# First attention of a two-block token tower: the maxima are subtracted by VectorE, and ScalarE takes one exponential of 512 columns in place of eight of 64

## The chip, the cores and the metric

The program runs on one core of a Trainium2 chip. The core has a matrix engine (TensorE, PE in the profile), VectorE (DVE), ScalarE (ACT), GpSimd (POOL) and SyncE (SP), which here does nothing but issue transfers; each engine takes its own instructions in the order in which they stand in the program, and they meet through semaphores. The metric is device microseconds of one execution; lower is better.

## What is computed

The reference embeds 64 images as 36 patches each, runs two blocks over the 2304 tokens and adds residuals. The change lies in the first attention. It works along the batch: for each patch position the 64 images are the sequence, with 8 heads of 16 features. Its scores are a content term and a position term that is shifted row by row, then a softmax:

```python
mat_ac = jnp.einsum('bhld,bhsd->bhls', q_u, k)
mat_bd = jnp.einsum('bhld,xhnd->bhln', q_v, p)
mat_bd = _rel_shift(mat_bd)
score = (mat_ac + mat_bd) * scaling
attn = jax.nn.softmax(score, axis=-1)
out = jnp.einsum('bhls,bhsd->bhld', attn, v)
```

After it come the output projection, a residual, a layer norm and another residual. The rest of the program (gated layers and a graph attention, a second attention, a layer of eight experts) starts when this part is wholly done.

## The kernel before

The function `block0` does the embedding, the first attention and the residuals after it. It works on 18 tiles of 128 tokens; a tile holds two patch positions of 64 images. Every engine runs its own list of stages through `pipeline`: in step i, a stage with lag g works on tile i - g, stages are issued in the order of the list, and the middle ten steps are a loop on the chip (two tiles in each turn, since all buffers come in pairs), the others are written out. A stage waits for semaphores that say that its input is there and that its buffer is free.

For one tile the way is: ScalarE issues the load of the patches; TensorE embeds them (line 374); VectorE adds the bias and normalises (578 to 591); TensorE turns the tile and makes queries, keys and values. The position term is then made for all 127 offsets (TensorE, line 445), copied out by ScalarE (`keep_positions`, line 473, tile `bd`), written to DRAM by SyncE (344) and read back with a slanted address so that it arrives shifted as tile `bs` (351): this round trip through DRAM is the shift of the reference. SyncE's list is two stages, in this order:

```python
pipeline(sp, [(shift_back, 3), (store, 6)], TILES, *LOOP)
```

`shift_back` waits for `bd`, issues the write, waits until it has landed, and issues two reads. `store` (357) waits for the finished tile `h2` of three tiles earlier and issues two writes of it. So the write of `bd` of a tile stands in SyncE's queue behind the store of an older tile, and that behind the reads of the tile before.

VectorE's stage `scores` (634) adds `bs` to the content term and leaves the sum in `s1`; `maxima` (640) finds the negated maximum of each head, `less`. ScalarE's `exponentials` (480) takes eight exponentials of 64 columns, one for each head, because each head has its own maximum, which goes in as the activation's bias; the last one signals `exp_done`. TensorE turns the result (`turn_probs`, 393), ScalarE copies it (487), TensorE multiplies with the values and a column of ones (`attend`, 407), VectorE inverts the sums and divides (614, 619), TensorE turns (`turn_o`, 435), ScalarE copies (517), TensorE projects (452), VectorE adds bias and residual (645, 650), takes the statistics (652 to 657), GpSimd makes the inverse root (538), VectorE normalises (602) and adds (608, tile `h2`), and SyncE stores.

VectorE's order within a step matters here. From one `scores` to the next it runs: `normalise` (591) and `bias_out` (645) of the step, then `maxima` (640), `first_residual` (650 to 657), `reciprocals` and `divide` (614, 619), `normalise2` (602), `values` (628), `embedded` (578 to 586), `second_residual` (608), and again `scores`.

TensorE's order within a step is keys, queries, attend, embed, content, turn_x, positions, turn_o, turn_probs, values, project_out; `embed` waits for `att_biased` (line 645), since it shares a PSUM bank with the projection. GpSimd has two inverse roots and one product (`kb`, line 555) in each step.

Of the kernel before, what the change touches and what calls it, by code (L numbers as in the profile page):

```python
# [24 lines left out]
ALU = mybir.AluOpType  # L25
ACT = mybir.ActivationFunctionType
X = mybir.AxisListType.X

P = 128
IMAGES, POSITIONS = 64, 36  # L30
CHUNKS = 6
HEADS, HD = 8, 16
# [60 lines left out]
def pipeline(eng, stages, tiles, loop_from, loop_to):  # L93


    last = tiles + max(lag for _, lag in stages)

    def step(u, c):
        for stage, lag in stages:
            t = Tile(u, c, lag, tiles)  # L100
            if t.live:
                stage(t)

    for i in range(2 * loop_from):
        step(i // 2, i % 2)
    with eng.Fori(loop_from, loop_to) as u:
        step(u, 0)
        step(u, 1)
    for i in range(2 * loop_to, last):
        step(i // 2, i % 2)  # L110
# [15 lines left out]
def over(ap, axis, count, shape):  # L126

    return ap.unsqueeze(axis).broadcast_to(shape)


def tower(nc, patches, weights, weights1, columns, rows, b2_rows, W1, W2, zeros, empty, out,
          bd_dram, hs_dram, sorted_dram):
    with ExitStack() as ctx:
# [59 lines left out]
        with ExitStack() as ctx0:  # L193
            block0(nc, ctx0, part_sem, banks, bank01, W, col, row, w, w1, cols, bias_rows, patches, weights, weights1,
                   columns, rows, weights_in, weights1_in, stored, bd_dram, hs_dram, zeros, pads_zero, image_masks)
# [14 lines left out]
def block0(nc, ctx, sem, banks, bank01, W, col, row, w, w1, cols, bias_rows, patches, weights, weights1,  # L210
# [4 lines left out]
    def pair(name, shape, dt=F32):  # L215
        return [sb(f"{name}{i}", shape, dt) for i in range(2)]
# [25 lines left out]
    s1 = pair("s1", [P, HEADS, IMAGES])  # L242
    less = pair("less", [P, HEADS])
    ex = pair("ex", [P, HEADS * IMAGES])
# [41 lines left out]
    ac_done = sem("ac_done")  # L286
    scores_added = sem("scores_added")
    max_found = sem("max_found")
    exp_done = sem("exp_done")
    pT_done = sem("pT_done")  # L290
    pT_copied = sem("pT_copied")
# [23 lines left out]
    }  # L315
    AT = {user: bank for name, bank in (("bank2", banks[2]), ("bank3", banks[3]), ("bank6", banks[5][:, 0, :]), ("bank7", banks[5][:, 1, :]))
          for user, _, _ in USERS[name]}

    def done(eng, sem_, t):

        eng.wait_ge(sem_, t.n + 1)

    def reused(eng, sem_, t):

        after(eng, sem_, t.n - 1)
# [134 lines left out]
    def _(act):  # L460
# [13 lines left out]
                                 ACT.Identity).then_inc(bd_copied, 1)  # L474

        def exponentials(t):
            done(act, max_found, t)
            reused(act, pT_done, t)
            for h in range(HEADS):
                e = nc.scalar.activation(ex[t.par][:, h * IMAGES:(h + 1) * IMAGES], s1[t.par][:, h, :], ACT.Exp,  # L480
                                         bias=less[t.par][:, h:h + 1])
            e.then_inc(exp_done, 1)

        def copy_probs(t):
            done(act, pT_done, t)
# [27 lines left out]
        def copy_o(t):  # L513
# [3 lines left out]
            nc.scalar.activation(oT[t.par][:, :], AT["o"][:, 0:P], ACT.Identity, bias=col("bv0")).then_inc(oT_copied, 1)  # L517

        pipeline(act, [(load_patches, 0), (copy_positions, 2), (exponentials, 5), (copy_x, 2), (keep_positions, 3),
                       (copy_o, 6), (copy_probs, 5), (copy_keys, 2), (queries(qv, bias_v, bd_done, qv_copied), 2),  # L520
                       (queries(qu, bias_u, ac_done, qu_copied), 2)], TILES, *LOOP)
# [39 lines left out]
    def _(dve):  # L561
# [76 lines left out]
        def maxima(t):  # L638
            done(dve, scores_added, t)
            nc.vector.tensor_reduce(less[t.par][:, :], s1[t.par][:, :, :], X, ALU.max, negate=True)\  # L640
              .then_inc(max_found, 1)

        def bias_out(t):
            done(dve, proj_done, t)
            nc.vector.tensor_tensor(att[t.par][:, :], AT["out"][:, 0:P], row("out_b"), ALU.add).then_inc(att_biased, 1)

        def first_residual(t):
# [8 lines left out]
            after(dve, rstd2_done, t.n - 1)  # L656
            nc.vector.tensor_scalar(ve2[t.par][:, :], mv2[t.par][:, 1:2], EPS, None, ALU.add).then_inc(ve2_done, 1)  # L657

        pipeline(dve, [(maxima, 4), (first_residual, 6), (reciprocals, 5), (divide, 5), (normalise2, 6), (values, 3),
                       (embedded, 0), (second_residual, 6), (scores, 3), (normalise, 0),  # L660
                       (bias_out, 5)], TILES, *LOOP)


# [880 lines left out]
```

## Time and profile before

| | |
|---|---|
| median of 3 runs | 517.02 us (515.9 to 517.76) |
| the profiled execution | 516.81 us |
| its span in the trace | 514.7 us |
| its mean granted TensorE clock | 0.865 of full speed |
| busy in the span: PE, DVE, ACT, POOL | 394.4, 312.8, 299.7, 172.1 us |
| first and last `scores` (line 634) | start at 24.98 and 146.21 us |
| last add of `block0` (line 608) | starts at 158.05 us |

The span holds three parts: `block0` until about 161 us, the second block until about 410 us, and the experts. The rows below are of two views. In the timeline a row gives the start in us, the duration in us, the engine, the line of the kernel, the operation, what it writes and reads, shapes, and how many instructions were merged into the row; in square brackets stands how long the engine was idle before, and what ended that. SPq and ACTq are the queues that issue transfers. In the groups of instructions a row gives line, engine, operation, operands, shapes and count, then busy us and mean ns of one, then the idle time before them and what ended it.

### The profile page before, as it was taken

The numbers are of one execution on the slowest core, as the hardware profiler recorded it, in microseconds if no ns is written. First come the engines' busy times: TensorE is split into PE (matmuls) and PEld (weight loads), VectorE is DVE, ScalarE is ACT, GpSimd is POOL, SyncE is SP. The second block draws the span as 40 slices with busy tenths as digits, with TensorE's granted clock in tenths as the row PEclk, the third lists the DMA queues.
The fourth block names the chain that finished last, engine by engine and source line by source line (L and its number), as shares of the span: only waits on it lengthen the run. The fifth ranks groups of instructions, "written<-read, shape, count | busy, mean of one in ns | idle before, by whom it ended". The sixth has DMA issues, their size and how long they took to land. (4 is left out here: it accounts for less than half of the span.)

```text
span 514.7 us, 12165 instructions
## 1 busy us (share of the span) xinstructions
PE 394.4 (77%) x2998; PEld 314.3 (61%) x2999; DVE 312.8 (61%) x1132; ACT 299.7 (58%) x994; POOL 172.1 (33%) x270
## 2 busy tenths in 40 slices
PE   4795999999761588999889889889998410099991
PEld 4564767666441466777677677677776310099991
DVE  2344676676663466798888888888875350035551
ACT  1463767777640245788777778778787200067770
POOL 1241323323211122343343343434332037524452
PEclk9977999999955556899999999999999655589996
DMA  5564665655412970000000000000000002223330
GB/s 175 194 219 118 189 189 178 185 173 153 135 35 63 371 297 7 4 15 11 15 15 9 9 17 9 9 17 9 9 18 20 13 29 89 77 69 94 101 88 26
DMA packets 45520, 44.44 MB, mean 86 GB/s; under 512 B 22840, under 2 KB 39052, under 8 KB 45040
## 3 DMA queue, kind: packets, MB, share of 16 engines
q1 hardware_dynamic: 40448, 31.33, 20.3%
q10 hardware_dynamic: 2592, 7.08, 4.3%
q0 software_dynamic: 2448, 5.65, 3.4%
q8 instruction: 14, 0.23, 0.2%
q14 instruction: 18, 0.15, 0.1%
HBM read 27.05 MB, written 17.90 MB: 87 GB/s over the span
## 5 line engine op out<-in xcount | busy, mean ns | idle before, releaser
L800 POOL TENSOR_TENSOR rstd<-ve,pow_col 108x1 f32<-108x1 f32 x66 | 37.0, 561 | 120.6 <-DVE ve L1054 120.6
L480 ACT ACTIVATE ex<-s,less 128x64 f32<-128x64 f32 x144 | 36.3, 336 | 17.8 <-DVE less L640 16.6
L967 ACT ACTIVATE ex<-bank,less 108x108 f32<-108x108 f32 x176 | 44.4, 361 | 0.4 <-DVE less L1180 0.4
L374 PE MATMUL bank<-w,patch 128*128 128x128 f32 x216 | 31.9, 303 | 11.2 <-DMA patch<-patches 5.6
L976 ACT ACTIVATE relu<-bank,cols 128x108 f32<-128x108 f32 x44 | 15.4, 350 | 40.8 <-PE bank L842 40.8
L903 PE MATMUL bank<-v,pT 108*108 108x68 f32 x352 | 36.4, 257 | 0.7 <-ACT pT L992 0.7
L1275 POOL DMA_INDIRECT out<-res,to x25 | 24.0, 959 | 38.3 <-DVE res L1452 36.1
L1363 ACT ACTIVATE hT<-bank,first_w 128x128 f32<-128x128 f32 x100 | 28.5, 368 | 13.9 <-PE bank L1324 13.9
L903 PEld LDWEIGHTS bank<-v,pT 108*108 108x108 f32 x352 | 35.3, 176 | 0.9 <-ACT pT L992 0.9
L374 PEld LDWEIGHTS bank<-w,patch 128*128 128x128 f32 x216 | 28.6, 212 | 11.7 <-issue 5.9
L634 DVE TENSOR_TENSOR s<-bank,bs 128x512 f32<-128x512 f32 x18 | 12.5, 692 | 36.1 <-DMA bs<-bd_dram 36.0
L1317 PE MATMUL bank<-w,nt 128*128 128x128 f32 x25 | 7.5, 301 | 34.9 <-DMA nt<-sorted_dram 34.9
L1356 ACT ACTIVATE t2T<-bank,cols 128x128 f32<-128x128 f32 x25 | 11.6, 465 | 37.7 <-PE bank L1317 37.5
L1436 DVE COPY first_w<-W_sb 128x516 f32 x25 | 10.8, 430 | 35.9 <-ACT hT L1363 33.6
L538 POOL TENSOR_TENSOR rstd<-ve,half_pow 128x1 f32<-128x1 f32 x18 | 9.9, 548 | 67.0 <-DVE ve L657 67.0
L1324 PE MATMUL bank<-t2T,first_w 128*128 128x128 f32 x200 | 29.1, 292 | 0.1
L1268 POOL DMA_INDIRECT sorted_dram<-sent,slot x22 | 21.6, 980 | 19.3 <-issue 19.3
L1339 PE MATMUL bank<-W_sb,hT 128*128 x200 | 27.4, 280 | 0.4 <-ACT hT L1363 0.4
L1324 PEld LDWEIGHTS bank<-t2T,first_w 128*128 128x128 f32 x200 | 25.9, 202 | 2.0 <-issue 0.8
L533 POOL TENSOR_TENSOR rstd<-ve,half_pow 128x1 f32<-128x1 f32 x18 | 9.9, 551 | 49.0 <-DVE ve L586 49.0
L1317 PEld LDWEIGHTS bank<-w,nt 128*128 128x128 f32 x25 | 3.7, 149 | 35.3 <-issue 34.9
L1339 PEld LDWEIGHTS bank<-W_sb,hT 128*128 128x128 f32 x200 | 24.3, 192 | 0.8 <-issue 0.6
(202 smaller groups left out, 1200.2 us busy)
## 6 DMA issues: line engine op xcount, KB each, us to landing
bd_dram<-bd SPq DMA_DIRECT2D x18, 508.0 KB, 2.8
patch<-patches ACTq DMA_DIRECT2D x18, 384.0 KB, 3.2
bs<-bd_dram SPq DMA_DIRECT2D x36, 128.0 KB, 3.1
sorted_dram<-empty SPq DMA_DIRECT2D x1, 3225.0 KB, 15.3
W_sb<-W SPq DMA_DIRECT2D x1, 2064.0 KB, 18.4
W_sb<-W SPq DMA_DIRECT2D x1, 2048.0 KB, 22.1
rest<-sorted_dram SPq DMA_DIRECT2D x25, 65.0 KB, 1.8
nt<-sorted_dram SPq DMA_DIRECT2D x25, 64.0 KB
```

Source lines behind the costliest of these rows:

```text
L374: mm = nc.tensor.matmul(AT["embed"][:, 0:P], patch[t.par][:, c * P:(c + 1) * P], W("tok", c * P, (c + 1) * P), start=(c == 0), stop=(c == ...
L480: e = nc.scalar.activation(ex[t.par][:, h * IMAGES:(h + 1) * IMAGES], s1[t.par][:, h, :], ACT.Exp, bias=less[t.par][:, h:h + 1])
L634: nc.vector.tensor_tensor(s1[t.par][:, :, :].rearrange("p (b h) j -> p b (h j)", b=2), AC[:, :, 0:HALF * IMAGES], bs[t.par][:, :].rearrang ...
L800: nc.gpsimd.tensor_tensor(rstd[t.par][:, :], ve[t.par][:, :], pow_col[0:G, :], ALU.pow)\
L903: mm = nc.tensor.matmul(T[0:G, b, at:at + FOUR], pT[t.par][:, h, :], v17[t.par][:, b * HALF:(b + 1) * HALF, :].rearrange("p h d -> p (h d) ...
L967: e = nc.scalar.activation(ex[t.par][:, h, :], S[0:G, h // HALF, (h % HALF) * G:(h % HALF + 1) * G], ACT.Exp, bias=less[t.par][:, h:h + 1])
L976: nc.scalar.activation(relu[t.par][:, :], at[:, 0:G], ACT.Relu, bias=col(f"tb{k}"))
L1268: pool.indirect_dma_start(out=sorted_dram, out_offset=bass.IndirectOffsetOnAxis(ap=slot[0:rows, g:g + 1], axis=0), in_=sent[0:rows, g, :], ...
L1275: pool.indirect_dma_start(out=out, out_offset=bass.IndirectOffsetOnAxis(ap=to[t.par][:, 0:1], axis=0), in_=res[t.par][:, :], in_offset=Non ...
L1324: mm = nc.tensor.matmul(HT[t.par][:, c * P:(c + 1) * P], first_w[t.par][:, c * P:(c + 1) * P], tT[t.par][:, :], start=True, stop=True)
L1339: mm = nc.tensor.matmul(YB[t.par][:, 0:P], hT[t.par][:, c * P:(c + 1) * P], W2_sb[:, bass.ds(e * FF + c * P, P)], start=(c == 0), stop=(c ...
L1363: g = nc.scalar.activation(hT[t.par][:, c * P:(c + 1) * P], HT[t.par][:, c * P:(c + 1) * P], ACT.Gelu_apprx_tanh, bias=first_w[t.par][:, F ...
```

## The change

VectorE gets a stage `centre` behind `maxima`: one addition over 128 x 512 elements, in place on `s1`, whose second operand is `less` with each of its eight columns read 64 times. It waits for `max_found` and signals a new semaphore, `centred`. ScalarE's `exponentials` waits for `centred` in place of `max_found`, and takes one exponential of 512 columns without a bias operand. Nothing else differs; the other engines' lists are as before.

```diff
@@ block0, semaphores
     max_found = sem("max_found")
+    centred = sem("centred")
     exp_done = sem("exp_done")
@@ block0, ScalarE
         def exponentials(t):
-            done(act, max_found, t)
+            done(act, centred, t)
             reused(act, pT_done, t)
-            for h in range(HEADS):
-                e = nc.scalar.activation(ex[t.par][:, h * IMAGES:(h + 1) * IMAGES], s1[t.par][:, h, :], ACT.Exp,
-                                         bias=less[t.par][:, h:h + 1])
-            e.then_inc(exp_done, 1)
+            nc.scalar.activation(ex[t.par][:, :], s1[t.par][:, :, :].rearrange("p h j -> p (h j)"), ACT.Exp)\
+              .then_inc(exp_done, 1)
@@ block0, VectorE
+        def centre(t):
+            done(dve, max_found, t)
+            nc.vector.tensor_tensor(s1[t.par][:, :, :], s1[t.par][:, :, :],
+                                    over(less[t.par][:, :], 2, IMAGES, [P, HEADS, IMAGES]), ALU.add).then_inc(centred, 1)
+
-        pipeline(dve, [(maxima, 4), (first_residual, 6), ...
+        pipeline(dve, [(maxima, 4), (centre, 4), (first_residual, 6), ...
```

VectorE's list in the loop on the chip, from one `scores` (the sum into `s`) to the inversion of the sums (`rs`). Before:

```order
L634 TENSOR_TENSOR s<-bank,bs 128x512
L591 TENSOR_SCALAR xn<-h,mv,rstd 128x128
L645 TENSOR_TENSOR att<-bank,bias_rows 128x128
L640 TENSOR_REDUCE less<-s 128x8
L650 ISA
L650 TENSOR_TENSOR h<-h,att 128x128
L652 BN_STATS st<-h 128x6
L654 BN_AGGR mv<-st 128x2
L657 TENSOR_SCALAR ve<-mv 128x1
L614 RECIPROCAL rs<-bank 128x8
```

The same place in VectorE's list now:

```order
L633 TENSOR_TENSOR s<-bank,bs 128x512
L590 TENSOR_SCALAR xn<-h,mv,rstd 128x128
L649 TENSOR_TENSOR att<-bank,bias_rows 128x128
L639 TENSOR_REDUCE less<-s 128x8
L644 TENSOR_TENSOR s<-s,less 128x512
L654 ISA
L654 TENSOR_TENSOR h<-h,att 128x128
L656 BN_STATS st<-h 128x6
L658 BN_AGGR mv<-st 128x2
L661 TENSOR_SCALAR ve<-mv 128x1
L613 RECIPROCAL rs<-bank 128x8
```

The addition (L644) stands between the maxima and the residual of an older tile; everything from the residual to the next `scores` is behind it.

ScalarE's list over one step, from the load of the patches to the next one's queries. Before:

```order
L463 DMA patch<-patches 128x768
L480 ACTIVATE ex<-s,less 128x64 x8
L493 ACTIVATE xT<-bank 128x256
L473 ACTIVATE bd<-bank 128x1016
L487 ACTIVATE pT<-bank 128x512
L511 ACTIVATE kS<-bank,cols 128x128
```

The same place in ScalarE's list now:

```order
L464 DMA patch<-patches 128x768
L480 ACTIVATE ex<-s 128x512
L492 ACTIVATE xT<-bank 128x256
L474 ACTIVATE bd<-bank 128x1016
L486 ACTIVATE pT<-bank 128x512
L510 ACTIVATE kS<-bank,cols 128x128
```

Eight instructions became one at the same place; the copies behind it are in the same order.

## Rows read from the trace of the kernel before

**Rows 1.** Groups by line and shape, 0 to 215 us: operations of the change and nearest.

```profile
L480 ACT ACTIVATE ex<-s,less 128x64 f32<-128x64 f32 x144 | 36.3, 336 | 17.8 <-DVE less L640 16.6 <-issue 1.1
...
L487 ACT ACTIVATE pT<-bank 128x512 f32<-128x512 f32 x18 | 10.7, 596 | 1.8 <-PE bank L393 1.7
```

**Rows 2.** Timeline of TensorE in the loop: two embeddings, and one projection.

```profile
101.11 1.61 PE L374 MATMUL bank<-w,patch 128*128 128x128 f32 x12
...
106.16 0.48 PE L452 MATMUL bank<-w,oT 128*128 128x128 f32 x2 [0.39 <-ACT oT L517]
...
114.89 1.61 PE L374 MATMUL bank<-w,patch 128*128 128x128 f32 x12
```

**Rows 3.** Timeline of ScalarE in the loop: what follows the exponentials.

```profile
110.85 0.38 ACT L493 ACTIVATE xT<-bank 128x256 f32<-128x256 f32 x1 [0.20 <-PE bank L399]
111.86 1.02 ACT L473 ACTIVATE bd<-bank 128x1016 f32<-128x1016 f32 x1 [0.63 <-PE bank L445]
```

**Rows 4.** Timeline of SyncE's queue: one round of an even tile, one odd write.

```profile
92.65 0.52 SPq L344 DMA_DIRECT2D bd_dram<-bd  x1
95.50 1.31 SPq L351 DMA_DIRECT2D bs<-bd_dram  x2
...
105.02 1.25 SPq L357 DMA_DIRECT2D hs_dram<-h  x2
106.38 0.52 SPq L344 DMA_DIRECT2D bd_dram<-bd  x1
...
113.14 0.32 SPq L344 DMA_DIRECT2D bd_dram<-bd  x1
```

**Rows 5.** Timeline of VectorE in the same round.

```profile
99.21 0.69 DVE L634 TENSOR_TENSOR s<-bank,bs 128x512 f32<-128x512 f32 x1 [1.67 <-DMA bs<-bd_dram]
...
100.07 0.28 DVE L645 TENSOR_TENSOR att<-bank,bias_rows 128x128 f32<-128x128 f32 x1
100.43 0.69 DVE L640 TENSOR_REDUCE less<-s 128x8 f32<-128x512 f32 x1
101.03 0.28 DVE L650 TENSOR_TENSOR h<-h,att 128x128 f32 x1
...
104.53 0.29 DVE L608 TENSOR_TENSOR h<-h,nrm 128x128 f32<-128x128 f32 x1
105.77 0.69 DVE L634 TENSOR_TENSOR s<-bank,bs 128x512 f32<-128x512 f32 x1 [0.95 <-DMA bs<-bd_dram]
```

**Rows 6.** Timeline of VectorE, early: an addition-like product of two SBUF operands, one repeated.

```profile
11.04 0.68 DVE L596 TENSOR_TENSOR pb<-pos_p,in_half 128x508 f32<-128x508 f32 x1
```

**Rows 7.** Timeline of SyncE's queue: first and last write of the even rounds.

```profile
50.85 0.33 SPq L344 DMA_DIRECT2D bd_dram<-bd  x1
...
133.08 1.29 SPq L344 DMA_DIRECT2D bd_dram<-bd  x1
```

**Rows 8.** Timeline of GpSimd and VectorE: a product on GpSimd, and one VectorE operation beside it.

```profile
105.25 1.04 POOL L555 TENSOR_TENSOR kb<-kS,in_half 128x512 f32<-128x512 f32 x1
...
130.20 1.04 POOL L555 TENSOR_TENSOR kb<-kS,in_half 128x512 f32<-128x512 f32 x1
130.26 1.06 DVE L602 TENSOR_SCALAR nrm<-h,mv,rstd 128x128 f32<-128x128 f32 x1 [0.30 <-POOL rstd L538]
```

**Rows 9.** Timeline, all engines, of the last tile of the first attention.

```profile
147.02 0.67 DVE L640 TENSOR_REDUCE less<-s 128x8 f32<-128x512 f32 x1
...
147.72 2.02 ACT L480 ACTIVATE ex<-s,less 128x64 f32<-128x64 f32 x8 [1.84 <-DVE less L640]
...
148.85 0.29 DVE L619 TENSOR_TENSOR on<-bank,rs 128x128 f32<-128x128 f32 x1
149.19 0.18 PEld L435 LDWEIGHTS bank<-w,on 128*128 128x128 f32 x1 [1.82 <-DVE on L619]
...
149.79 1.12 PE L393 MATMUL bank<-w,ex 128*128 128x128 f32 x4
...
150.95 0.60 ACT L487 ACTIVATE pT<-bank 128x512 f32<-128x512 f32 x1 [0.87 <-PE bank L393]
```

More of the change, by code:

```diff
@@ L657, in first_residual @@
             nc.vector.tensor_scalar(ve2[t.par][:, :], mv2[t.par][:, 1:2], EPS, None, ALU.add).then_inc(ve2_done, 1)
-        pipeline(dve, [(maxima, 4), (first_residual, 6), (reciprocals, 5), (divide, 5), (normalise2, 6), (values, 3),
+        pipeline(dve, [(maxima, 4), (centre, 4), (first_residual, 6), (reciprocals, 5), (divide, 5), (normalise2, 6), (values, 3),
                        (embedded, 0), (second_residual, 6), (scores, 3), (normalise, 0),
```

## Prediction

> **What bounds the kernel now.** I began with the groups of instructions, for what the replaced work costs: 144 exponentials of 64 columns take 0.336 us each [rows 1], eight in a row 2.02 us [rows 9]. That invites the sum 18 x 1.4 us = 25 us saved on ScalarE, so the next question is whether anything waits for ScalarE there. The timeline of the loop answers it: the copy behind the exponentials finds ScalarE idle for 0.20 us, waiting for TensorE, and the copy after that for 0.63 us [rows 3]. ScalarE has room; time given to it becomes waiting.
>
> TensorE comes next. From one embedding to the second next it takes 114.89 - 101.11 = 13.78 us for two tiles, with a wait of 0.39 us for ScalarE's copy of the heads in one of them [rows 2]. It looks nearly full, and as if it set the pace.
>
> Then VectorE, whose idle time in the loop lies ahead of `scores`, 1.67 and 0.95 us, ended by the transfer `bs` [rows 5]. This idle time looks like room for 0.7 us of new work. Whether it is depends on what starts that transfer, which is seen only in SyncE's queue. There the write of `bd` at 106.38 leaves right behind the two stores issued from 105.02 on (105.02 + 1.25 = 106.27) [rows 4], while the copy of `bd` it needs comes earlier in ScalarE's list. The store waits for `h2`, which VectorE finishes at 104.53 + 0.29 = 104.82 [rows 5]. So VectorE's own work decides when the transfer starts for which it later waits, and a loop closes. Round it once, over tiles of even number:
>
> - write of `bd` at 92.65 to issue of the read at 95.50: 2.85 us [rows 4]
> - read to the start of `scores` at 99.21: 3.71 us [rows 4, 5]
> - `scores` to the end of the add into `h2`, 104.82: 5.61 us [rows 5]
> - to the stores at 105.02: 0.20 us, and to the next write at 106.38: 1.36 us [rows 4]
>
> Together 13.73 us for two tiles, with no gap in it. That is TensorE's 13.78 within 0.05 us: two loops run at one pace, and the slower will set it. The odd tiles' loop has a little room: their write leaves 0.26 us behind the end of the copy of `bd` (111.86 + 1.02 = 112.88, write at 113.14) [rows 3, 4], so it is held by TensorE and ScalarE.
>
> **The change, part by part.** *Exponentials.* 512 columns cost ScalarE about 0.60 us by the copy of 512 columns [rows 1]; 1016 columns take 1.02 us [rows 3], so a column costs about 0.42 us / 504 = 0.83 ns, and from the 0.336 us of 64 columns I get 0.71 us as the other end. ScalarE saves 1.3 to 1.4 us a tile. In the loop this is worth nothing, since its next copy waits for TensorE [rows 3].
>
> *The addition.* VectorE has no row for it. The nearest is a product of two SBUF operands, one of them repeated, over 508 elements: 0.68 us [rows 6]. The lower end is an addition of 128 elements, 0.28 us [rows 5]; the upper end is an operation that stood beside a product on GpSimd, 1.06 us [rows 8]. A gain is excluded, since VectorE loses no instruction. It must also wait for the maxima, which the residual behind it need not: today the residual starts at 101.03, 0.60 us after the reduction's start and 0.09 before its end at 101.12 [rows 5]. With the addition it starts after 0.69 (reduction) + 0.03 (the gap at a semaphore, as ScalarE starts at 147.72 behind maxima that end at 147.69 [rows 9]) + 0.59 us (the addition's 0.68 less the same overlap of 0.09) = 1.31 us, so everything behind it shifts by about 0.71 us a tile (0.31 us at the lower end, 1.09 at the upper). Queued behind the waiting addition are the residual, the inverted sums, the division, `values`, the next embedding's bias and `h2`; ScalarE, SyncE and through them the round trip wait for these.
>
> *What the shift does in the loop.* In the even loop the 5.61 us become 6.32 and the round 14.44 us. The idle time before `scores` doesn't take it up: `scores` waits for a transfer that itself starts 0.71 us later. Even writes run from 50.85 (tile 4, which I take as unmoved) to 133.08 (tile 16) [rows 7], six rounds: 6 x 0.71 = 4.26 us. TensorE has 101.11 - (100.07 + 0.28) = 0.76 us between `bias_out` and the embedding that waits for it [rows 2, 5]; after one or two rounds this is used up and TensorE is pulled along, idle ahead of the embedding. The odd loop has the same addition in it, its stores and writes stand in the same queue, and it follows.
>
> *Beside GpSimd.* The normalisation at 130.26 takes 1.06 us and ends at 131.32, 0.08 us behind the product on GpSimd that ran from 130.20 to 131.24 [rows 8]: VectorE can be held up by that product. The addition starts about 1.95 us after `scores`, when the product is over (105.25 to 106.29, `scores` at 105.77, addition near 107.6) [rows 5, 8]. But the product now comes 0.71 us later, and the normalisation that follows an odd `scores` (105.77 + 0.61 = 106.38, just behind the product) falls into it, for 0.1 to 0.5 us by how far the odd `scores` has moved too. In the odd loop this eats its room; I book 0.1 us at the end. Page "SBUF — State Buffer", section "SBUF: two separate sides", of the Trainium skill speaks against the change here: VectorE and GpSimd share a pair of SBUF ports as an exclusive lock, and a VectorE operation with two SBUF inputs, as the addition is, can be shut out for a whole GpSimd operation. The trace agrees that the loser waits for the other's end, for the normalisation; by the rule each addition that met a product would cost up to 1 us more, 0 by the places above.
>
> *The last tile.* Nothing is behind it to refill, and one would expect the shorter exponentials to show: the maxima end at 147.69, the addition at about 148.40, the exponential at about 149.1 in place of 149.74 [rows 9]. But TensorE's list has `turn_o` of the tile before ahead of `turn_probs`. `turn_o` waits for a division that now ends at 148.85 + 0.29 + 0.71 = 149.85 and starts at about 149.90 in place of 149.19. Between it and the four turns behind it lie at least its weight load, 0.18 us, and at most today's 0.60 us, in which the turns are held by the exponential [rows 9]; with 0.32 us, my estimate nearer to the weight load, they start at 150.22 in place of 149.79 (150.08 to 150.50 with the ends). The copy at 150.95 and all behind it move by 0.43 us.
>
> *Sum.* 4.26 + 0.10 + 0.43 = 4.79 us. On the profiled execution (span 514.7 us, 516.81 with what lies around it): 521.6 us. That execution is 0.21 us below the median of the runs shown, which I leave out as noise. Everything behind the first attention starts later and is unchanged. With the ends for the addition: 6 x 0.31 = 1.9 us and next to nothing in the last tile give 518.7; 6 x 1.09 + 0.1 + 0.8 = 7.4 us give 524.2. I stay at the 508-element row, which has the same kind of operation, nearly the size and a repeated operand; the likeliest case's own range is 519.8 to 523.4.
>
> **The rivals.**
>
> *A. The idle time is real room.* If the write of `bd` were not paced by the stores, VectorE's 0.95 to 1.67 us of idle time would swallow 0.71 us, TensorE would keep its 13.78 us, and only the last tile's 0.43 us would be left: 517.2, no change that could be measured (0.3%, 1.55 us, is about what can be told from none). For it speaks that TensorE is nearly full; against it that four durations and the queue add up to the observed round with nothing left.
>
> *B. The even loop has hidden room like the odd one.* With some 0.3 us a round, 6 x 0.41 + 0.43 = 2.9 us: 519.7 and, if two rounds are swallowed whole, 518.9. For it: the sum of the round is 0.05 us short of TensorE's. Against it: the write leaves 0.11 us after the last store's issue, which leaves nowhere to hide 0.3 us.
>
> *C. Faster, by the exponentials' latency.* In the drain, where the embeddings have ended, ScalarE waits for the maxima, as at 147.72 for 1.84 us [rows 9]. From maxima to exponential's end a tile takes 0.71 + 0.61 in place of 2.02, 0.70 us less. Were this the path for the last three tiles, it would give 3 x 0.70 = 2.1 us: 514.7. It decides from the point where TensorE's turns wait for the exponential and for nothing of VectorE's. For it: the turns at 149.79 are held by the exponential now. Against it: the drain's tiles start with the round trip, and `turn_o` comes first. Page "VectorE: DVE Perf Modes", section "The TRN2 errata", of the Trainium skill would have it so for the whole loop: each instruction with an SBUF source pays a fixed latency, so one large one beats many small. The trace agrees about the price, 2.02 us against about 0.6, and not about its place on the path.
>
> **How the numbers follow.** Forecast 0.73, A 0.12, B 0.10, C 0.05. A is within 0.3%, C faster by more, the forecast slower by more; B is slower, but for 0.03 that fall under 0.3%. So slower 0.73 + 0.07 = 0.80, same 0.12 + 0.03 = 0.15, faster 0.05. The range goes from 517.4, which takes in B and cuts A in half, to 523.9, just short of the upper end; about 0.15 is left out.
>
> **What would show it.** In the trace after: `centre` 18 times at 0.65 to 0.72 us; one exponential of 0.60 to 0.71 us, 18 times; the even round of writes 14.3 to 14.6 us; the last `scores` near 150.5; TensorE idle ahead of the embedding, released by line 649, and the idle time before `scores` still there. In the last tile the turns wait for `turn_o`, not for the exponential. Wrong would be: an even round of 13.8 us (A), one of 14.1 to 14.2 (B), a last `scores` at 146.2 with the last add before 157 (C), or an addition far from 0.68 us.

## The result, and the profile after

The changed kernel takes 525.28 us in the median of four runs (522.7 to 528.41), the kernel before 516.72 us on the same chip (515.9 to 517.76): a ratio of 1.017, with a 95% interval of 1.011 to 1.023, or about 8.6 us lost. That is slower, as forecast, but above the whole forecast range (517.4 to 523.9). The profiled execution took 528.41 us, the longest of the four, 11.6 us above the profiled execution of before; its trace holds the loss in full, and the steps below are read from it.

First the operations that were changed, in the groups of instructions from 0 to 225 us, columns as in [rows 1]:

```profile
L644 DVE TENSOR_TENSOR s<-s,less 128x512 f32<-128x512 f32 x18 | 12.5, 692 | 0.6
L480 ACT ACTIVATE ex<-s 128x512 f32<-128x512 f32 x18 | 11.3, 630 | 39.1 <-DVE s L644 39.1
L375 PE MATMUL bank<-w,patch 128*128 128x128 f32 x216 | 32.1, 305 | 17.7 <-DVE att L649 11.9 <-DMA patch<-patches 5.5 <-DVE h L577 0.4
```

The addition takes 692 ns, 18 times, against the 0.68 us taken from [rows 6]. One exponential takes 630 ns against 2.02 us for eight [rows 9]. ScalarE's busy time in the whole span falls from 299.7 to 275.8 us, VectorE's rises from 312.8 to 323.8. And TensorE now waits ahead of the patch embedding for line 649, `bias_out`, 11.9 us in all, where the same line of before has 5.2: it is pulled along by VectorE, as was forecast.

What was not forecast stands in the queues. Timeline from 74 to 88 us, the queues of SyncE and ScalarE with one copy of `bd` and one embedding (the file is one line longer than before: the write is L345, the read L352, the stores L358, the patch load L464, the copy L474):

```profile
74.09 0.34 ACTq L464 DMA_DIRECT2D patch<-patches  x1
74.56 0.32 SPq L345 DMA_DIRECT2D bd_dram<-bd  x1
...
78.17 1.02 ACT L474 ACTIVATE bd<-bank 128x1016 f32<-128x1016 f32 x1 [0.76 <-PE bank L446]
79.08 1.32 SPq L352 DMA_DIRECT2D bs<-bd_dram  x2
...
81.57 0.37 ACTq L464 DMA_DIRECT2D patch<-patches  x1
82.04 0.52 SPq L345 DMA_DIRECT2D bd_dram<-bd  x1
...
84.25 2.53 PE L375 MATMUL bank<-w,patch 128*128 128x128 f32 x12 [2.49 <-DVE att L649]
...
86.91 1.31 SPq L352 DMA_DIRECT2D bs<-bd_dram  x2
```

From the write of `bd` to the issue of its read it is now 79.08 - 74.56 = 4.52 us, and for the next tile 86.91 - 82.04 = 4.87, where [rows 4] had 2.85. Each time a patch load had been issued 0.47 us ahead of the write. In the trace of before, the load follows the write at a distance, as in this piece of its timeline:

```profile
99.36 0.32 SPq L344 DMA_DIRECT2D bd_dram<-bd  x1
100.70 0.34 ACTq L463 DMA_DIRECT2D patch<-patches  x1
102.02 1.32 SPq L351 DMA_DIRECT2D bs<-bd_dram  x2
```

There the load leaves 1.34 us behind the write, and the write takes 2.66 us. In all tiles from 4 to 13 of before it leaves 1.3 to 2.2 us behind, and these writes take 2.63 to 2.87 us. What passes through the 16 transfer engines during one write is shown by the view of transfers. First after, 74.5 to 79.1 us, with the patch loads on q10 (packets, MB, share of the 16 engines):

```profile
q10 hardware_dynamic: 144, 0.39, 37.9%
```

and before, 99.4 to 102 us:

```profile
q10 hardware_dynamic: 11, 0.03, 14.1%
```

In before 0.03 MB of patches pass while the write is under way, in after the whole 0.39 MB. They take 37.9% of 4.6 us, 1.74 us of all the engines, and the write has become 1.86 us longer. The Trainium skill, page "DMA: Bandwidth & Descriptors", section "Queues, rings and completion order", says that the rows of SyncE's and ScalarE's transfers lie on the same 16 engines, which take turns between them packet by packet, and that the signal of a finished transfer lands on an engine only after all earlier writes of that engine, across its queues. The trace agrees with the first by these shares; whether the second adds to it can't be read off.

The six even rounds run from the write of tile 4 to that of tile 16:

```profile
51.82 0.33 SPq L345 DMA_DIRECT2D bd_dram<-bd  x1
...
143.32 0.58 SPq L345 DMA_DIRECT2D bd_dram<-bd  x1
```

They take 14.47, 15.75, 16.41, 14.75, 15.07 and 15.05 us: 91.5 us where before took 82.23 [rows 7] and 86.64 (six times 14.44) was forecast. So about half of the loop's loss is the forecast one. That the other half comes from writes that meet a load is what the runs without loads test.

### The profile page after: what moved, and what is told of

Same layout as the page of the kernel before. It is cut to its first block and busy times, and to the rows that moved or that the text cites. A ratio compares the mean times of both kernels' runs of the same rounds, so it can differ in the third digit from the quotient of the medians.

```text
span 526.3 us, 12057 instructions
## 1 busy us (share of the span) xinstructions
PE 398.1 (76%) x2998; PEld 316.4 (60%) x2999; DVE 323.8 (62%) x1150; ACT 275.8 (52%) x868; POOL 172.6 (33%) x270
## 5 line engine op out<-in xcount | busy, mean ns | idle before, releaser
L375 PE MATMUL bank<-w,patch 128*128 128x128 f32 x216 | 32.1, 305 | 17.7 <-DVE att L649 11.9
L375 PEld LDWEIGHTS bank<-w,patch 128*128 128x128 f32 x216 | 28.9, 213 | 18.4 <-issue 12.9
L980 ACT ACTIVATE relu<-bank,cols 128x108 f32<-128x108 f32 x44 | 15.4, 350 | 40.7 <-PE bank L846 40.7
L1367 ACT ACTIVATE hT<-bank,first_w 128x128 f32<-128x128 f32 x100 | 28.5, 368 | 13.7 <-PE bank L1328 13.7
L480 ACT ACTIVATE ex<-s 128x512 f32<-128x512 f32 x18 | 11.3, 630 | 39.1 <-DVE s L644 39.1
L1360 ACT ACTIVATE t2T<-bank,cols 128x128 f32<-128x128 f32 x25 | 11.6, 464 | 37.7 <-PE bank L1321 37.6
L474 ACT ACTIVATE bd<-bank 128x1016 f32<-128x1016 f32 x18 | 18.3, 1017 | 12.5 <-PE bank L446 12.5
## 6 DMA issues: line engine op xcount, KB each, us to landing
sorted_dram<-empty SPq DMA_DIRECT2D x1, 3225.0 KB, 15.4
```

The lines of the kernel that those rows point to most:

```text
L375: mm = nc.tensor.matmul(AT["embed"][:, 0:P], patch[t.par][:, c * P:(c + 1) * P], W("tok", c * P, (c + 1) * P), start=(c == 0), stop=(c == ...
L474: nc.scalar.activation(bd[t.par][:, :].rearrange("p (b n) -> p b n", b=2), BD[:, :, 0:4 * REL], ACT.Identity).then_inc(bd_copied, 1)
L980: nc.scalar.activation(relu[t.par][:, :], at[:, 0:G], ACT.Relu, bias=col(f"tb{k}"))
L1367: g = nc.scalar.activation(hT[t.par][:, c * P:(c + 1) * P], HT[t.par][:, c * P:(c + 1) * P], ACT.Gelu_apprx_tanh, bias=first_w[t.par][:, F ...
```

## The experiments

For each run of a profile I quote the time from the write of tile 4 to the last `scores`, called the loop below (it leaves out the first tiles, which differ by some us between kernels, and the drain's end). Before: 146.21 - 50.85 = 95.36 us [rows 7]; after: 157.59 - 51.82 = 105.77 us.

**The two halves of the change, each alone.** First the addition alone, in the kernel before, into a spare tile that nothing reads:

```
+        def centre(t):
+            done(dve, max_found, t)
+            nc.vector.tensor_tensor(spare[t.par][:, :, :], s1[t.par][:, :, :], over(less[t.par][:, :], 2, ...), ALU.add)
...
-        pipeline(dve, [(maxima, 4), (first_residual, 6), ...
+        pipeline(dve, [(maxima, 4), (centre, 4), (first_residual, 6), ...
```

> The kernel before with VectorE's addition at the place of the change, but written into a spare tile that nobody reads; the eight exponentials with their bias stay, and wait for the maxima as before. Theory L (the loop of scores, h2, store, write of bd, read of bs, with the write now also running into the patch load): the addition lengthens the loop just as in the changed kernel, so 521 to 528 us, and writes of bd of 4.5 us or more turn up where the write follows a patch load by about 0.5 us. Rival S (ScalarE's new timing causes the loss): no more than 517.5 us.

Measured: 526.4 us, ratio 1.018 (1.011 to 1.026), which can't be told from the change itself; loop 105.10 us. One of its three longest writes, from its timeline:

```profile
120.20 0.34 ACTq L464 DMA_DIRECT2D patch<-patches  x1
120.65 0.32 SPq L345 DMA_DIRECT2D bd_dram<-bd  x1
125.32 1.32 SPq L352 DMA_DIRECT2D bs<-bd_dram  x2
```

Load 0.45 us ahead, write 4.67 us. The addition alone gives the whole loss, within the intervals.

Then the exponential alone, in the kernel before; the maxima are found and not subtracted:

```
-            for h in range(HEADS):
-                e = nc.scalar.activation(ex[t.par][:, h * IMAGES:(h + 1) * IMAGES], s1[t.par][:, h, :], ACT.Exp,
-                                         bias=less[t.par][:, h:h + 1])
-            e.then_inc(exp_done, 1)
+            nc.scalar.activation(ex[t.par][:, :], s1[t.par][:, :, :].rearrange("p h j -> p (h j)"), ACT.Exp)\
+              .then_inc(exp_done, 1)
```

> The changed kernel without VectorE's addition: one exponential of 512 columns straight on the scores, waiting for the maxima, which are still found but not used (the subtraction is left out). Theory L: VectorE's list is that of before, so the loop is that of before: even rounds of 13.7 to 13.8 us, last scores at 146 us, the time within 0.3% of before; at best 0.7 us less from the last tile's shorter exponential. Rival S: slower by 3 us or more, since ScalarE's timing is that of the changed kernel.

Measured: 515.97 us, ratio 1.000 (0.996 to 1.003); loop 95.69 us. Behind the exponentials ScalarE copies `xT`; that copy in the groups of instructions, 0 to 225 us (in the kernel before it waits for TensorE for 9.0 us in all):

```profile
L491 ACT ACTIVATE xT<-bank 128x256 f32<-128x256 f32 x18 | 6.9, 383 | 27.6 <-PE bank L399 27.6
```

And its timeline at the last tile's turns:

```profile
148.48 0.63 ACT L479 ACTIVATE ex<-s 128x512 f32<-128x512 f32 x1 [2.08 <-DVE less L638]
149.95 0.18 PEld L435 LDWEIGHTS bank<-w,on 128*128 128x128 f32 x1 [2.06 <-DVE on L617]
...
150.22 1.06 PE L393 MATMUL bank<-w,ex 128*128 128x128 f32 x4
```

Most of the 1.4 us that ScalarE saves in each tile turn into waiting ahead of that copy, 27.6 us over the 18 tiles for 9.0. In the last tile the exponential ends at 149.11 and the turns start at 150.22, 0.27 us behind the start of `turn_o`'s weights: they wait for `turn_o`, and the 0.39 us that the last tile is shorter from its last `scores` to the copy behind the turns is all that the exponential gives.

**Both kernels without the loads that collide.** The loads of 16 of the 18 patch tiles are left out, so that later tiles embed the first two again (TensorE then waits for the first load of each buffer only); first of after:

```
         def load_patches(t):
-            reused(act, tok_done, t)
+            if not isinstance(t.n, int) or t.n > 1:
+                return
             act.dma_start(patch[t.par][:, :], patches[t.n]).then_inc(patch_in[t.par], 16)
```

> The changed kernel with patches loaded for the first two tiles only (16 of 18 loads of 384 KB are left out, later tiles embed the first two again). Theory L with the collision: no write of bd over 3.1 us in the loop, even rounds of 14.4 to 14.6 us, and the time near the 521.6 us that was forecast (520.5 to 522.5). If the long writes have another cause than the patch load: they stay, and the time stays at 524 to 526 us.

Measured: 516.35 us, ratio to the kernel before with its loads 1.001 (0.997 to 1.005); loop 99.66 us. From its timeline (the file is one line longer still):

```profile
88.95 0.53 SPq L345 DMA_DIRECT2D bd_dram<-bd  x1
91.78 1.31 SPq L352 DMA_DIRECT2D bs<-bd_dram  x2
...
103.41 0.52 SPq L345 DMA_DIRECT2D bd_dram<-bd  x1
```

The write takes 2.83 us and the round 103.41 - 88.95 = 14.46 us. Even writes run from 45.04 to 131.53: 86.49 us for the six rounds that I had put at 86.64. The addition is in this kernel unchanged, and its rounds are the ones forecast; what has gone are the long writes (the longest is 3.67 us, in one round of 15.3 us). The level of the time (520.5 to 522.5 us expected) was missed, since I had taken the forecast's level for it: without loads the start of the program is shorter too, which needs the same edit made to the kernel before.

> The kernel before with the same 16 patch loads left out. Theory L with the collision: its writes of bd already left 1.3 to 1.7 us ahead of the patch load and took 2.66 to 2.87 us, so nothing to gain in the loop: within 1 us of before, at most some us from the first tiles, where the loads compete with the weights. If the loads slow every transfer: 2 us or more faster.

Measured: 513.52 us, ratio 0.995 (0.992 to 0.998); loop 95.93 us, even rounds 12.9 to 13.9 us but for one. The time is 2.1 us below that of before, more than the 1 us expected for the loop; but the loop is not shorter (95.36 in before), and the write of tile 4 leaves at 48.26 us in place of 50.85, so what is gained up to the loop's end lies ahead of the loop. Without loads the change costs 516.35 - 513.52 = 2.8 us in medians and 99.66 - 95.93 = 3.7 us in the loop, with them 8.6 and 10.4. The round that stands out, 15.4 us, holds a write of 4.48 us with no load near it; the view of transfers during it (61.9 to 66.4 us) has one packet of another kind:

```profile
q8 instruction: 1, 0.02, 1.9%
```

**The loop opened at its store.** If the even loop closes through the stores that wait for `h2` ahead of the write, a store made one step later, which then waits for an `h2` long finished, opens it:

```
-        pipeline(sp, [(shift_back, 3), (store, 6)], TILES, *LOOP)
+        pipeline(sp, [(shift_back, 3), (store, 7)], TILES, *LOOP)
```

First in after:

> The changed kernel with SyncE's store one step later (lag 7 in place of 6), so that the write of bd no longer stands behind a store that waits for VectorE. Theory L: the loop is opened, the write leaves about 0.26 us behind the copy of bd, 1.3 us ahead of the patch load as in the kernel before, rounds are TensorE's 13.8 us, no long writes: 516 to 518 us, of which 0.4 us is the last tile's. Rival V (VectorE is simply too full with the addition): no gain, 524 to 528 us.

Measured: 513.64 us, ratio 0.995 (0.991 to 0.999); loop 93.88 us. Its timeline, stores, copy of `bd`, `h2`, write, load and read of one tile:

```profile
103.78 1.25 SPq L358 DMA_DIRECT2D hs_dram<-h  x2
105.16 1.02 ACT L474 ACTIVATE bd<-bank 128x1016 f32<-128x1016 f32 x1 [0.76 <-PE bank L446]
105.67 0.29 DVE L607 TENSOR_TENSOR h<-h,nrm 128x128 f32<-128x128 f32 x1
106.21 0.33 SPq L345 DMA_DIRECT2D bd_dram<-bd  x1
108.51 0.34 ACTq L464 DMA_DIRECT2D patch<-patches  x1
108.83 1.31 SPq L352 DMA_DIRECT2D bs<-bd_dram  x2
```

The stores leave at 103.78, before the `h2` of this step at 105.67; the write leaves 0.03 us behind the copy of `bd` (105.16 + 1.02 = 106.18), the load 2.30 us behind the write, and the write takes 2.62 us. Rounds are TensorE's 13.78 to 13.81 again (tiles 5 to 12), with the whole addition in the kernel, so VectorE is not too full for it. The store was what turned VectorE's 0.7 us a tile into a loss. The time is even below that of before. A second run with more rounds:

> The changed kernel with the later store once more, in five rounds against the kernel before, since it came out ahead of both kernels. If it is ahead: a ratio of 0.993 to 0.998 with an interval below 1, even rounds of 13.8 us. If the first result was scatter: an interval that reaches 1.

Measured: 514.82 us over twelve runs, ratio 0.996 (0.993 to 0.999), again ahead of the kernel before.

The same edit in the kernel before, to see whether the change has any part in that gain:

> The kernel before with the same later store. Theory L: TensorE's pace of 13.8 us stays, so within 0.3% of before, at most 1 us less from the drain, where the write waited for the store. If the store was what set the pace before: 2 us or more faster.

Measured: 515.75 us, ratio 0.997 (0.994 to 1.000); loop 95.45 us with one write of 5.12 us in the drain, beside an instruction packet as above. So the later store may give that small gain without the change; that the change adds to it isn't shown, as the intervals overlap. Nor do the traces show where the gain lies: the last add into `h2` starts at 157.82 and 157.16 us in the two runs of after and at 159.33 in this one, for 158.05 in before, and what follows it takes 353.7, 356.4 and 356.7 us for 356.6.

**The collision without the change.** The kernel before, with the loads of tiles 8 to 17 issued one step early, behind the copy of `bd`, so that they leave ahead of the write; nothing is added or taken away (ScalarE's rolled loop ends a round earlier, so that the last step loads no tile beyond the end):

```
-        pipeline(act, [(load_patches, 0), ..., (keep_positions, 3), ...], TILES, *LOOP)
+        pipeline(act, [(load_patches, 0), ..., (keep_positions, 3), (load_next, -1), ...], TILES, 4, 8)
```

> The kernel before with the patch load of tiles 8 to 17 issued by ScalarE right behind the copy of bd of the step before, which is about 1 us ahead of SyncE's write of bd. Nothing is added or left out. Theory L with the collision: the writes of tiles 5 to 13 take 4.2 to 5 us in place of 2.66 to 2.87, each even round is 15.2 to 15.8 us, and the time grows by 5 to 9 us: 521 to 526 us. If the order of load and write doesn't matter: within 1 us of before.

Measured: 524.62 us, ratio 1.018 (1.010 to 1.026); loop 102.37 us. One write in its timeline, behind the read of the tile before:

```profile
107.64 1.32 SPq L351 DMA_DIRECT2D bs<-bd_dram  x2
109.47 0.34 ACTq L471 DMA_DIRECT2D patch<-patches  x1
110.94 0.52 SPq L344 DMA_DIRECT2D bd_dram<-bd  x1
...
114.88 1.31 SPq L351 DMA_DIRECT2D bs<-bd_dram  x2
```

Load 1.47 us ahead, write 3.94 us. The load also falls into the read of the tile before: the `scores` that needs it starts at 112.60, 4.96 us behind the read, and VectorE is idle for 3.22 us ahead of it. The time lies in the expected range, the steps only in part: the writes of tiles 5 to 13 take 2.67 to 4.29 us (4.2 to 5 expected), the even rounds 14.1 to 17.1. With no operation added, loads that run beside the round trip cost 7.0 us in the loop and 7.7 in time, nearly as much as the change. About 1.5 us came in one step from TensorE: behind a wait of 1.63 us its granted clock is 0.50 (1.2 GHz) from 68.79 to 72.20 us, from the embedding to `turn_o` it takes 4.95 us there for 3.44 in the next step, and the next write leaves right behind the copy of `bd`.

**The add into `h2` earlier.** In after, the add into `h2` is moved ahead of `values` and the embedding's bias in VectorE's list, so that less stands between `scores` and `h2`:

```
-        ... (normalise2, 6), (values, 3), (embedded, 0), (second_residual, 6), (scores, 3), ...
+        ... (normalise2, 6), (second_residual, 6), (values, 3), (embedded, 0), (scores, 3), ...
```

> The changed kernel with VectorE's add into h2 right behind the normalisation that it needs, ahead of the values and the next embedding's bias (these took 1.67 us from line 602 to line 608 in the loop before). Theory L: the loop gets 1.2 to 1.4 us shorter, more than the addition's 0.71, so rounds fall back to TensorE's 13.8 us, no long writes, 516 to 518 us. Rival V: VectorE does the same work in all, so no gain, 524 to 528 us.

Measured: 521.0 us, ratio 1.009 (1.006 to 1.011); loop 97.76 us. The expected 516 to 518 us were missed. From `scores` to `h2` it is 5.7 us in the steady rounds, little under the 6.2 of after; the rounds are 14.1 to 14.24 us and not 13.8. No write takes over 2.87 us. With no load that meets a write the six rounds cost 84.83 us, 2.6 more than before, and the time 4.0 us, against 9.27 and 8.6 for the change. But it is not the loop through the store that sets these rounds. Its timeline, GpSimd and VectorE:

```profile
92.86 1.04 POOL L554 TENSOR_TENSOR kb<-kS,in_half 128x512 f32<-128x512 f32 x1
92.94 1.05 DVE L590 TENSOR_SCALAR xn<-h,mv,rstd 128x128 f32 x1
```

From 78.7 to 128.4 us each of the eight normalisations behind `scores` starts beside GpSimd's product and takes 1.05 us, where the others take 0.34: 0.71 us a tile, as much as the addition's shift. VectorE has no room for both. Ahead of `scores` it is idle for 0.06 us at most in tiles 7 to 14, and in the round from 92.4 us on it waits for no other engine for longer than 0.31 us. So VectorE's own list sets this pace, and the price of the loop through the store alone is to be read from the runs without loads.

**A quarter of the addition.** The kernel before with an addition of 128 of the 512 columns into a spare tile; the edit is that of the addition alone with `[:, 0:2, :]`.

> The kernel before with an addition of only 128 of the 512 columns into a spare tile, at the place of the change (eight exponentials as before). By the rows of 128-element additions it takes 0.28 us, so all behind it shifts by 0.31 us. Theory L with the collision: the even round becomes 14.0 us, the write slips 0.26 us a round against the patch load, 1.6 us in six rounds, which is just not enough to fall behind it, so no or one long write: 517.5 to 519.5 us. If the loss goes with the addition's length: a quarter of 8.6 us and the wait, 519 to 520.5 us.

Measured: 522.88 us, ratio 1.013 (1.006 to 1.020); loop 100.29 us. The expected 517.5 to 519.5 us were missed. The first rounds are 14.0 to 14.3 us, as expected, but the odd write slips against its load with every round, until here, in its timeline:

```profile
115.93 0.37 ACTq L464 DMA_DIRECT2D patch<-patches  x1
115.98 0.32 SPq L345 DMA_DIRECT2D bd_dram<-bd  x1
120.28 1.32 SPq L352 DMA_DIRECT2D bs<-bd_dram  x2
```

the load leads by 0.05 us and the write takes 4.30 us. This smaller addition comes to the collision too, only later; whether a still smaller one would is not shown.

**The load moved behind.** In after, the loads of tiles 8 to 17 issued behind the exponential in ScalarE's list:

```
-        pipeline(act, [(load_patches, 0), (copy_positions, 2), (exponentials, 5), (copy_x, 2), ...
+        pipeline(act, [(load_patches, 0), (copy_positions, 2), (exponentials, 5), (load_later, 0), (copy_x, 2), ...
```

> The changed kernel with the patch load of tiles 8 to 17 issued behind the exponential in place of ahead of it, some 1.5 to 2 us later, which keeps it behind the write of bd. Theory L with the collision: no write above 3.1 us in the loop from tile 9 on, even rounds of 14.4 to 14.6 us, and the time near the 521.6 us that was forecast (519.5 to 523). If the long writes have another cause: as the changed kernel, 524 to 528 us.

Measured: 524.98 us, ratio 1.014 (1.008 to 1.021); loop 104.42 us. The writes from tile 9 on are short, as expected, but the rounds of tiles 8 to 13 are 14.6 to 15.3 us (14.4 to 14.6 expected) and the time, expected at 519.5 to 523, didn't come back. Its timeline:

```profile
104.38 0.32 SPq L345 DMA_DIRECT2D bd_dram<-bd  x1
106.71 0.34 ACTq L472 DMA_DIRECT2D patch<-patches  x1
107.03 1.32 SPq L352 DMA_DIRECT2D bs<-bd_dram  x2
...
111.72 0.69 DVE L641 TENSOR_TENSOR s<-bank,bs 128x512 f32<-128x512 f32 x1 [1.48 <-DMA bs<-bd_dram]
```

The write takes 2.65 us, and the load, now 0.32 us ahead of the read, makes that longer: 111.72 - 107.03 = 4.69 us from read to `scores`, where [rows 4, 5] had 3.71. In this loop the load costs time at either end of the round trip. But 3.0 us of the loss have another source: the first even round takes 16.69 us for 13.65 in before. Its write takes 5.09 us, with an instruction packet in it and the load 2.71 us behind; TensorE then waits for 1.41 us, and its granted clock is 0.50 from 60.92 to 64.33 us.

**Loads first, with the loop open.** The kernel before with both edits, the load ahead of the write and the store a step later:

> The kernel before with both edits, the patch load ahead of the write of bd and the later store. Theory L: long writes alone cost little where the loop through the store is open, since a late scores then delays no store that the next write waits for; another loop (embedding, copy of bd, round trip, bias_out, embedding two steps on) has about 1.3 us of room. Writes of 3 to 4.3 us, rounds of 13.8 to 14.2 us, 516 to 519 us. If long writes cost in themselves: as before_load_first, 522 us or more.

Measured: 521.56 us, ratio 1.008 (1.005 to 1.011); loop 100.89 us. The level, 516 to 519 us, was missed. Until tile 10 the rounds are 13.7 to 14.2 us in spite of writes of 3.4 to 4.5 us: the open loop does swallow them. Then, in its timeline:

```profile
99.14 0.34 ACTq L471 DMA_DIRECT2D patch<-patches  x1
100.11 0.32 SPq L344 DMA_DIRECT2D bd_dram<-bd  x1
104.66 1.32 SPq L351 DMA_DIRECT2D bs<-bd_dram  x2
105.83 0.34 ACTq L471 DMA_DIRECT2D patch<-patches  x1
...
110.51 0.69 DVE L642 TENSOR_TENSOR s<-bank,bs 128x512 f32<-128x512 f32 x1 [4.30 <-DMA bs<-bd_dram]
...
111.80 2.90 PE L374 MATMUL bank<-w,patch 128*128 128x128 f32 x12 [2.60 <-DVE att L653]
```

one round trip meets two loads, 4.55 us for the write and 5.85 for the read, and TensorE stands for 2.60 us behind `bias_out`. A second loop, from the embedding through `bd`, the round trip, `scores` and `bias_out` to the next embedding, holds without the store; here it had room for one collision and not for two. The stall has a second price: TensorE's granted clock is 0.50 from 110.28 to 117.11 us, the embedding takes 2.90 us where the one before took 1.58, and from its start to `turn_o` it is 5.83 us for 3.41. The next write waits for this, as it leaves 0.03 us behind the copy of `bd`; so about 2.4 us of this step are the clock's, where the whole loop lost 5.5 us.

## Why the prediction was right or wrong

- *ScalarE's saving is worth nothing.* Right: the exponential alone gives a ratio of 1.000. Its duration was 0.63 us (0.60 to 0.71 forecast).
- *The addition.* Right: 692 ns for 0.68, and the interval from `scores` to `h2` grew from 5.4 to 5.8 us to 6.1 to 6.4 in tiles 4 to 12, by 0.6 to 0.7 for 0.71.
- *The even loop closes through the stores, and rounds at 14.44 us.* Right as a mechanism: without loads six rounds take 86.49 us for 86.64 (82.90 without the addition), and a later store brings 13.78 back.
- *The failed step is the first term of that loop, "write of `bd` [...]: 2.85 us".* I carried it over as a constant, from a trace in which the load always left 1.3 us or more behind the write. That distance was itself made by the loop's pace. TensorE and ScalarE, with a shorter list, set when the load leaves, VectorE and the stores when the write does; once VectorE's loop is the slower one, the write falls back against the copy of `bd`. In [rows 3, 4] it leaves 0.26 us behind that copy, in after 0.97 us in tile 6, 2.07 in tile 7 and 2.85 in tile 8 (the write's start less the end of ScalarE's copy, as there). So it slides into the next load, takes 4.5 to 4.9 us, TensorE stalls (2.49 us at 84.25), load and write are apart again, and the slide starts anew: 4.71 us in tile 13. The rounds in between are 14.5 to 15.1 us. That the load and the write meet at other tiles in other runs would fit the spread of 522.7 to 528.4 us, but isn't shown: the runs' mean granted clock differs too, 0.859 in the longest and 0.880 in the shortest. In the loop itself the clock is not the cause. Behind the wait at 84.25 it is 0.50 from 84.66 to 88.07 us, and the embedding takes 2.53 us where that of the step before, at the full clock, took 1.58. But the round of that write, 16.37 us, is the 14.45 us of after without loads and the 1.86 that the write is longer; the round of tile 13, at the full clock and with a write of 4.71 us, takes 16.35.
- *The sum.* 6 x 0.71 = 4.26 us was mis-sized: those six rounds cost 9.27 us. By the 86.49 us without loads some 4.26 of them are the addition's, and 5.0 the collisions'.
- *Tile 4 "taken as unmoved".* Its write came 0.97 us later in after (51.82), but kernels with no addition and all their loads have it at 50.80 to 52.04 us too, so I can't put that down to the change.
- *Beside GpSimd, 0.10 us.* In the six even rounds of after two normalisations behind a `scores` met a product, 0.50 us (at 73.72) and 0.97 us (at 135.76) where others take 0.34: 0.8 us of VectorE's time, though how much of it lay on the path isn't shown. The addition met no product in the loop, as forecast. It met one in an early tile, here in after_add_early:

```profile
32.02 1.06 POOL L554 TENSOR_TENSOR kb<-kS,in_half 128x512 f32<-128x512 f32 x1
32.17 1.46 DVE L644 TENSOR_TENSOR s<-s,less 128x512 f32<-128x512 f32 x1
```

  The addition, 0.15 us behind the product, takes 1.46 us in place of 0.69 and ends 0.55 us behind it. In after it started at 31.59, 0.02 us ahead of the product, and took its 0.69 us; there the product took 1.56 us for 1.04. The Trainium skill, page "SBUF — State Buffer", section "SBUF: two separate sides", says that the shared pair of ports is an exclusive lock, held for the whole instruction by whichever of the two starts first. The trace agrees: in both the one that started later was held.
- *The last tile, 0.43 us.* From the last `scores` to the copy behind the turns (at 162.67 in after) it was 0.34 us longer, in the forecast way. Timeline of after:

```profile
157.59 0.69 DVE L633 TENSOR_TENSOR s<-bank,bs 128x512 f32<-128x512 f32 x1 [2.15 <-DMA bs<-bd_dram]
...
159.83 0.63 ACT L480 ACTIVATE ex<-s 128x512 f32<-128x512 f32 x1 [3.48 <-DVE s L644]
...
161.31 0.18 PEld L436 LDWEIGHTS bank<-w,on 128*128 128x128 f32 x1 [3.46 <-DVE on L618]
...
161.58 1.06 PE L394 MATMUL bank<-w,ex 128*128 128x128 f32 x4
```

  The exponential ends at 160.46 and the turns start at 161.58, right behind `turn_o`, as in the forecast (0.27 us behind its weights, for the 0.32 assumed).
- *The rivals.* A (the idle time is room) falls by the addition alone, 526.4 us. B (hidden room) falls by the rounds without loads, 14.3 to 14.5 us but for two. C (faster by latency) falls by the exponential alone. The case that occurred was none of them: a transfer that the shift moves into another one. The idle time before `scores` was on the list of what to watch; the load beside the write was not.

## What to carry to other kernels

Before a step that is late is priced by the durations of a trace, look in that trace at which transfer on another queue stands next to each transfer of the loop, and how far; if the two are paced by different engines, a lasting shift can bring them together, and the transfer's duration is then not the one in the row. A store that waits for late work, ahead of an early transfer in one queue, ties the loop to that work: one step more of delay for the store (here the ratio of the changed kernel went from 1.017 to 0.995 and 0.996) is worth trying before any operation is made cheaper. Fewer instructions on an engine that waits gave nothing, 24 us of ScalarE in this case. And an order that shortens one path can put an operation beside another engine's, as the normalisation came beside GpSimd's product: its duration, too, is to be read again.

## What the runs showed of the hardware

- A write of 508 KB from SyncE's queue, by how far the 384 KB load from ScalarE's was issued ahead of it (tiles 4 to 13 of all traces): load 0.05 to 0.5 us ahead, 4.3 to 5.1 us; 0.8 to 1.8 us ahead, 3.4 to 4.6; 2.2 to 2.4 us ahead, 2.7 to 3.05; load 0.1 to 0.6 us behind, 3.2 to 3.5; 0.7 to 1.1 us behind, 2.7 to 3.2; 1.2 us or more behind, 2.6 to 2.95. So a load that leads by little costs the write up to 2.4 us, and one that follows by the same time about 0.8: which of two overlapping transfers is first matters more than that they overlap.
- Ten writes from tile 4 on were long with no load issued within 2.6 us of them (not counted above): 4.48, 5.09, 5.12 and 5.17 us in four kernels, 3.67 in a fifth, and 3.6 to 3.9 at tile 16 in five, before among them. An instruction packet of 0.02 MB passed in the same stretch every time. With 1.9% of 16 engines over 4.5 us it takes one engine 1.4 us. That one engine so held makes the whole write late is argued from the packet's presence, not tried; where a packet met only the edge of a write, the write took 2.6 to 2.95 us.
- From the last `scores` to the last add into `h2` it is 12.57 us in after and 11.84 in before, 0.39 us more than the later turns explain. In after VectorE is idle there for 0.45 us ahead of a statistics instruction, with no releaser named in the trace. The other kernels with the whole addition take 12.55 to 12.58 us too. The cause stays open.
